# Chebyshev source rows: 392 gathers in the second pass, or rows carried in edge order through the layers

## The diff under test

The scores stage also stores the source nodes' rows in edge order (`x_src`). The last hop adds the rows' own product with `dense0` and the residual to its sums, norms them and stores them in edge order (`src[0]`); a small fix pass corrects the runs that cross partitions. The four rounds carry these rows as a third kind of chunk, 28 for each round, and `r3` joins them into new rows of `x2` at `NP` and behind. The 56 node joins of the last round move from `r3` to `r4`, which writes them to a table of its own, `x2_plain`, masked to nodes without incoming edges; `x2` is cleared in `r3`, and `r4` puts the edge rows either at the node or, where the node has outgoing edges, at the row of its last one. The first Chebyshev pass reads both tables and adds them, and no longer stores `v0`; the second reads the source rows of `x2` in order, transposes and multiplies them itself (`ps_own`) in place of the 392 fetches of `c_own`. Some index tables move from the second Chebyshev pass to `r4`, and four barriers are added.

```diff
+    t.x_src = dram("x_src", [TILES // CT, P, CT * D])
...
+                    sp.dma_start(t.x_src[bass.ds(i * 2 + u, 1)].rearrange("o p (c d) -> p (o c) d", c=CT),
+                                 got[:, u, :, 0:D]).then_inc(kept[u], 16)
...
                 def _(ago):
+                    if rows_too:
+                        for i, u in ago(0):
+                            wait(sp, xt_done, order(i, u) - 1)
+                            sp.sem_inc(sp_passed, 1)
+                            sp.dma_start(xs[:, u % 2].rearrange("p c d -> p (c d)"),
+                                         t.x_src[bass.ds(order(i, u), 1)].rearrange("o p e -> p (o e)")).then_inc(xs_in[u], 16)
...
+                    if rows_too:
+                        for i, u in ago(NORM):
+                            sp.wait_ge(v_ready[u], i + 1)
+                            sp.sem_inc(sp_passed, 1)
+                            sp.dma_start(t.g_rows.rearrange("(p j) w -> p j w", p=P)[:, bass.ds(order(i, u) * CT, CT), :],
+                                         v[:, u % 2]).then_inc(v_kept[u], 16)
+                        for i, u in ago(NORM + 1):
+                            sp.wait_ge(y1_ready[u], i + 1)
+                            sp.sem_inc(sp_passed, 1)
+                            sp.dma_start(t.src[0].rearrange("(p j) w -> p j w", p=P)[:, bass.ds(order(i, u) * CT, CT), :],
+                                         y1[:, u % 2]).then_inc(y1_kept[u], 16)
                     if not nodes:
...
+                if rows_too:
+                    for i, u in ago(NORM):
+                        dve.wait_ge(root_ready[u], i + 1)
+                        nc.vector.reciprocal(stat[:, u % 2, 3, :], stat[:, u % 2, 2, :]).then_inc(inv_ready[u], 1)
+                        dve.wait_ge(inv_ready[u], i + 1)
+                        dve.wait_ge(v_ready[u], i + 1)
+                        past(dve, y1_kept, i, u, 2, 16)
+                        nc.vector.scalar_tensor_tensor(y1[:, u % 2], v[:, u % 2], 1.0, stat[:, u % 2, 3, :].unsqueeze(2).to_broadcast([P, CT, D]),
+                                                       ALU.mult, ALU.mult).then_inc(y1_ready[u], 1)
+            if rows_too:
+                nc.vector.tensor_copy(t.tail[:, 0:D], out[:, 1, CT - 1, 0:D])
 
...
+                    if rows_too:
+                        act.wait_ge(xt_done, order(i, u) + 1)
+                        past(act, x_product, i, u, 2)
+                        nc.scalar.copy(xt[:, u % 2, 0:3 * P], ps_x[:, 0:3 * P])
+                        nc.scalar.copy(xt[0:D, u % 2, 3 * P:], ps_x[0:D, 3 * P:]).then_inc(xt_read, 1)
+                if rows_too:
+                    for i, u in ago(KEEP):
+                        act.wait_ge(x_product[u], i + 1)
+                        past(act, v_kept, i, u, 2, 16)
+                        past(act, y1_ready, i, u, 2)
+                        nc.scalar.copy(v[:, u % 2].rearrange("p c d -> p (c d)"), ps_o[:, u % 2, 0:CT * D]).then_inc(v_ready[u], 1)
+                        past(act, summed, i, u, 2)
+                        nc.scalar.activation(sq[:, u % 2].rearrange("p c d -> p (c d)"), ps_o[:, u % 2, 0:CT * D], ACT.Square).then_inc(sq_ready[u], 1)
...
+            if rows_too:
+                pe.wait_ge(blank, 1)
+
+                @staged(pe, ROUNDS, RING, 1)
+                def _(ago):
+                    for i, u in ago(0):
+                        pe.wait_ge(*chained(i, u))
+                        wait(pe, rt_read, order(i, u))
+                        for m in range(C):
+                            for c in range(CT):
+                                ins = nc.tensor.transpose(ps_rt[:, m, c // 4, c % 4 * P:(c % 4 + 1) * P],
+                                                          acc[:, u % 2, c, m * P:(m + 1) * P], t.ident[:])
+                        ins.then_inc(rt_done, 1)
+                        pe.wait_ge(xs_in[u], (i + 1) * 16)
+                        wait(pe, xt_read, order(i, u))
+                        for n in range(3):
+                            nc.tensor.transpose(ps_x[:, n * P:(n + 1) * P], xs[:, u % 2, 2 * n:2 * n + 2, :].rearrange("p c d -> p (c d)"), t.ident[:])
+                        nc.tensor.transpose(ps_x[0:D, 3 * P:], xs[:, u % 2, CT - 1, :], t.ident[:]).then_inc(xt_done, 1)
+                    for i, u in ago(1):
+                        pe.wait_ge(out_ready[u], i + 1)
+                        pe.wait_ge(xt_read, order(i, u) + 1)
+                        for n in range(3):
+                            nc.tensor.matmul(ps_o[:, u % 2, n * P:(n + 1) * P], xt[:, u % 2, n * P:(n + 1) * P], t.dense0[:],
+                                             start=False, stop=True, skip_group_check=True)
+                        nc.tensor.matmul(ps_o[:, u % 2, 3 * P:CT * D], xt[0:D, u % 2, 3 * P:], t.dense0[0:D, 0:D],
+                                         start=False, stop=True, skip_group_check=True).then_inc(x_product[u], 1)
+                    for i, u in ago(0):
+                        past(pe, out_ready, i, u, 2)
+                        past(pe, v_ready, i, u, 2)
+                        past(pe, sq_ready, i, u, 2)
+                        nc.tensor.matmul(ps_o[:, u % 2, 0:CT * D], t.ones3[:], nothing[:], start=True, stop=False, skip_group_check=True)
+                        pe.wait_ge(rt_read, order(i, u) + 1)
+                        for c in range(CT):
+                            for m in range(C):
+                                ins = nc.tensor.matmul(ps_o[:, u % 2, c * D:(c + 1) * D], rt[:, m, c * P:(c + 1) * P], t.wo_c[:, m, :],
+                                                       start=False, stop=m == C - 1, skip_group_check=True)
...
+    recycle(nc)
+    rows_fix(nc, t, "x1_fix", t.src[0], 0)
...
                             nc.vector.tensor_copy(y[:, u, :, D], t.dis[:, at])
-                            ins = nc.vector.tensor_copy(y[:, u, :, D + 1], t.dinv[:, at])
+                            nc.vector.tensor_copy(y[:, u, :, D + 1], t.dinv[:, at])
+                            ins = nc.vector.tensor_copy(y[:, u, :, D + 2], t.row_of[:, at])
...
+            nc.vector.tensor_scalar(t.no_in[:], tmp[:, 2, :], -1.0, 1.0, ALU.mult, ALU.add)
+            c.link(nc.vector.tensor_scalar(last_out[:, 1, :], last_out[:, 0, :], NONE, None, ALU.is_lt))
+            c.link(nc.vector.scalar_tensor_tensor(last_out[:, 0, :], last_out[:, 0, :], float(NP), tmp[:, 3, :], ALU.add, ALU.subtract))
+            c.link(nc.vector.tensor_tensor(last_out[:, 0, :], last_out[:, 0, :], last_out[:, 1, :], ALU.mult))
+            c.link(nc.vector.tensor_tensor(t.row_of[:], last_out[:, 0, :], tmp[:, 3, :], ALU.add))
...
-def round_pass(nc, t, name, first_chunk, chunks, tkind, table, own, nps, nkind, n_in, n_out, t_out):
...
+def round_pass(nc, t, name, first_chunk, chunks, tkind, table, own, nkind, by_node, by_source, t_out, clear=None):
+
+
+
+    (nn, n_in, n_out), (ns, s_in, s_out) = by_node, by_source
+    nps = nn + ns
     steps, units = chunks // 2, 2 * (nps + 1)
-    first, tjoin, njoin = tkind == "first", tkind == "join", nps > 0 and nkind == "join"
+    first, tjoin, njoin = tkind == "first", tkind == "join", nkind == "join"
...
+                                            in_=yt[:, s, c, :], in_offset=None, bounds_check=NP + EP - 1,
                                             oob_is_err=False).then_inc(put_done[s], 16)
 
-            for j in range(chunks + 1):
+            lag = 3 if tjoin else 0
+            for j in range(chunks + lag):
                 if j < chunks:
                     gather(j)
-                if tjoin and j > 0:
-                    scatter(j - 1)
+                if tjoin and j >= lag:
+                    scatter(j - lag)
             if tjoin:
                 for s in range(2):
...
                     s = sub(u)
+                    if of_source(u) and clear is not None:
+                        sp.dma_start(nodes_of(clear, i * 2 + s), blank[:]).then_inc(blanked, 16)
                     if not is_t(u):
-                        after(sp, turned, *n_back(i, u, 4))
+                        after(sp, turned, *n_back(i, u, IN))
                         sp.sem_inc(sp_passed, 1)
-                        sp.dma_start(in0[:, n_slot(u)], nodes(n_in, i, u, D)).then_inc(in0_ok[u], 16)
+                        given = sources(s_in, i, u, D) if of_source(u) else nodes(n_in, i, u, D)
+                        sp.dma_start(in0[:, n_slot(u)], given).then_inc(in0_ok[u], 16)
...
-                        source = edges(t.own_t, i, sub(u), D) if is_t(u) else nodes(t.own1, i, u, D)
-                        sp.dma_start(x1[:, slot(u)], source).then_inc(x1_ok[u], 16)
+                        source = (edges(t.own_t, i, sub(u), D) if is_t(u) else
+                                  sources(t.src[0], i, u, D) if of_source(u) else nodes(t.own1, i, u, D))
+                        sp.dma_start(x1[:, j_slot(u)], source).then_inc(x1_ok[u], 16)
...
                         sp.wait_ge(y_ready[u], i + 1)
```

(122 more changed lines are left out.)

195 lines of the change are left out of this document (126 added, 69 removed).

## What the kernel has to compute

```python
x = _layernorm(x + _L0_gnn_ref(x, ...))                          # attention, 5 hops over 4 heads, then W_o
x = _layernorm(x + _L1_gnn_ref(x, edge_index, W, b, gamma, beta, 4))   # 4 rounds
x = _layernorm(x + _L2_gnn_ref(x, edge_index, edge_weight, W, bias))   # Chebyshev, K = 3
x = _layernorm(x + _L3_gnn_ref(x, edge_index, ...))              # gin: sum of relu(h[src]), batch norm, W2

# _L1: one of four rounds (every node has a loop of its own)
h = x @ W
agg = segment_sum(h[src] * norm[:, None], dst) + b
x = layernorm(agg) * gamma + beta

# _L2
w = -dinv[row] * edge_weight * dinv[col]
prop = lambda t: segment_sum(w[:, None] * t[col], row)
Tx1 = prop(x)
out = x @ W[0] + Tx1 @ W[1] + (2.0 * prop(Tx1) - x) @ W[2] + bias
```

## Where the time went without the edit

| | us |
|---|---|
| time, median of 3 | 11939.54 (11934.17 to 11954.9) |
| span of the profiled execution | 11926.9 |
| GpSimd (POOL) busy | 7982.4 (67%) |
| VectorE (DVE) busy | 6264.4 (53%) |
| TensorE (PE) busy | 5189.3 (44%) |
| ScalarE (ACT) busy | 2458.7 (21%) |

### Its profile

The page is one execution under the profiler, slowest core; times in us unless marked ns, Lnnn a source line. Parts: engine busy times, 40 slices in busy tenths (PEclk is TensorE's granted clock), DMA queues, the critical chain, the costliest instruction groups (busy, mean ns, idle before and its releaser), DMA issues. The chain is left out here.

```text
span 11926.9 us, 102357 instructions
## 1 busy us (share of the span) xinstructions
PE 5189.3 (44%) x22423; PEld 3589.6 (30%) x22423; DVE 6264.4 (53%) x12751; ACT 2458.7 (21%) x4317; POOL 7982.4 (67%) x7869
## 2 busy tenths in 40 slices
PE   1719994000000244445655778833335422222245
PEld 1403221000000244444444556622224322222234
DVE  8931114887878544465555669933336533321127
ACT  0102221022222211122322333310003211000035
POOL 0767776776767677754766766567767677777730
PEclk9959997555555555576776777755555555555578
DMA  2412222554545211176654656622229833311148
GB/s 107 163 22 57 57 57 55 192 161 149 164 150 165 89 41 41 38 249 198 166 158 155 197 177 194 191 67 57 57 59 323 236 65 65 63 48 46 45 157 248
DMA packets 1247797, 1471.21 MB, mean 123 GB/s; under 512 B 843713, under 2 KB 948738, under 8 KB 1244410
## 3 DMA queue, kind: packets, MB, share of 16 engines
q1 hardware_dynamic: 951992, 1127.40, 29.9%
q0 software_dynamic: 277328, 269.94, 10.7%
q10 hardware_dynamic: 18290, 72.03, 1.5%
HBM read 830.95 MB, written 772.36 MB: 134 GB/s over the span
## 5 line engine op out<-in xcount | busy, mean ns | idle before, releaser
L2550 POOL DMA_INDIRECT r_got<-state,comb_src x1176 | 1209.8, 1029 | 454.9 <-issue 350.4
L330 POOL DMA_INDIRECT payload_or_bias_rows<-payload,place x784 | 885.2, 1129 | 587.4 <-POOLq L522 259.7
L1339 POOL DMA_INDIRECT hop_got<-edges_b,next_col x784 | 788.7, 1006 | 272.0 <-issue 238.5
L1339 POOL DMA_INDIRECT hop_got<-edges_a,next_col x784 | 782.1, 998 | 269.1 <-issue 238.4
L1588 PE MATMUL hop_ps_into<-hop_out,span_s 128*128 128x256 f32 (+1 forms) x10 | 5.6, 662 | 1966.6 <-DVE hop_out L1480 1965.8
L1528 ACT COPY hop_got<-hop_zeros 128x1792 f32<-128x1792 f32 x224 | 377.4, 1685 | 1508.7 <-DVE hop_ps_msg L1431 1099.0
L1588 PEld LDWEIGHTS hop_ps_into<-hop_out,span_s 128*128 128x128 f32 x10 | 2.5, 311 | 1969.1 <-DVE hop_out L1480 1968.1
L1480 DVE SCALAR_TENSOR_TENSOR hop_out<-hop_out,hop_runs_now,hop_ps_msg 128x256 f32<-128x256 f32 x1176 | 565.4, 481 | 51.0
L1351 POOL DMA_INDIRECT sum<-hop_out,put_s x392 | 432.3, 1103 | 119.5 <-issue 119.5
L2687 DVE TENSOR_REDUCE r_stat<-r_sq 128x14 f32<-128x896 f32 x196 | 211.9, 1081 | 567.8 <-ACT r_sq L2857 567.4
L2558 POOL DMA_INDIRECT x<-r_yt,put_t x392 | 403.8, 1030 | 146.6 <-issue 118.8
(11 more groups left out here) (727 smaller groups left out, 16895.6 us busy)
## 6 DMA issues: line engine op xcount, KB each, us to landing
edges_a<-hop_out SPq DMA_DIRECT2D x112, 896.0 KB
edges_b<-hop_out SPq DMA_DIRECT2D x112, 896.0 KB
hop_side<-x_dst SPq DMA_DIRECT2D x280, 224.0 KB, 4.0
r_in<-state SPq DMA_DIRECT2D x112, 448.0 KB, 4.9
x_and_sums<-c_y SPq DMA_DIRECT2D x56, 896.0 KB, 6.1
bn_in<-x_and_sums SPq DMA_DIRECT2D x56, 896.0 KB, 4.8
r_own<-state SPq DMA_DIRECT2D x84, 448.0 KB, 5.3
g_rows<-r_gx SPq DMA_DIRECT2D x84, 448.0 KB, 3.0
```

Source lines behind the costliest of these rows:

```text
L330: nc.gpsimd.indirect_dma_start(out=rows[:, n, :], out_offset=None, in_=t.pay, in_offset=bass.IndirectOffsetOnAxis(t.place[:, k, n:n + 1], ...
L1339: pool.indirect_dma_start(out=got[:, u, c, :], out_offset=None, in_=table, in_offset=at, bounds_check=EP - 1, oob_is_err=False).then_inc(g ...
L2550: pool.indirect_dma_start(out=got[:, n, c - b * CT, :], out_offset=None, in_=table, in_offset=bass.IndirectOffsetOnAxis(idx[:, at + c:at + ...
```

## A guess before measuring

GpSimd's fetches were taken to bound the second Chebyshev pass, VectorE round 3; minus 600 us there and plus 170 given back elsewhere led to 11,510 us, range 11,400 to 11,640, faster by over 0.2% at 0.95.

## On the chip

The edit saved 3.2% of the run time.

The changed kernel took 11566.49 us, median of four runs from 11542.93 to 11567.32, against 11941.57 us for the kernel before: a ratio of 0.9678, 95% interval 0.9664 to 0.9692.

What follows compares the result with a forecast made beforehand.

Steps and rivals of the forecast that it cites:

- two stages: Second Chebyshev pass, minus 435 us, and round 3, minus 165 us: together minus 600 us.
- Round 3: Round 3: bound by VectorE, which loses some 210 of about 700 us; then 392 fetches bound it near 535: minus 165.
- The second pass: Second Chebyshev pass: 392 GpSimd fetches go, about 500 us of fetching stays, TensorE close behind; 550 us, minus 435.
- Round 2: Round 2: TensorE, 78% busy for 84 chunks, comes level with the fetches at 112: plus 55 us.
- Round 4: Round 4: takes the 56 node joins under its 784 fetches, VectorE a third busy: plus 25 us.
- Round 1, the hop and the rest: Round 1's halves plus 30 us together; last hop, first Chebyshev pass, wider rows, fix pass and barriers plus 60.

## Afterwards

### Why the prediction came out right, and where it was off

The time, 11,566 us, lies in the range of 11,400 to 11,640 and 56 us above the likeliest case of 11,510. The forecast was minus 600 us from two stages and plus 170 that the added work gives back. The two stages gave 501 us, the work of the change gave back 94 in sum, and 47 more came from the sort, whose instructions the change leaves as they are: two errors of about 100 and 76 us partly cancelled, so that the total lies so close is in part luck.

The main cause of the measured gain is that the 392 fetches of the source rows left the second Chebyshev pass, in which GpSimd had issued 784 fetches without a break: the pass went from 1023.6 to 675.3 us, minus 348.3, where the whole lost 361.5 us between the profiled executions. Round 3, minus 152.8, is the other gain; losses elsewhere took back 140 us.

- **The second pass, minus 435 forecast, minus 348 measured.** This is the step that failed. It said that the remaining fetches would set the pace, about 9 us for a group of seven tiles, with TensorE close behind. TensorE's need was put right: 72 busy us in 100 at 11.37 us a group is 8.2 us, for 5.0 before and 3.4 estimated on top. But neither engine set the pace. In a group of 11.37 us, VectorE waits 2.8 us for the load of the messages that the first pass kept (c_sides), and that load stands in SyncE's program behind two stores, one of which waits for the sums at the end of VectorE's turn before. The wait had been hidden: before, VectorE waited for the fetches far longer, 487.9 us in 51 groups or 9.6 us each. With the stores issued one group later and nothing else the pass took 555.8 us, where 550 was forecast, and the whole 0.9565 of the kernel before. With the source rows' own product, TensorE's added work, left out the pass took 674.9 us, the same as with it. The Trainium skill, page "DMA: Bandwidth & Descriptors", section "Rules for kernel authors", says to issue a DMA early and wait for its semaphore late; the run with later stores agrees, by 119.5 us in this pass, though there it is the stores that had to move.
- **Round 3, minus 165 forecast, minus 153 measured.** VectorE was the limit at 91 busy us in 100; with 28 source joins in place of 56 node joins GpSimd issues at the full rate again, 76.33 in 100, and its 392 fetches are the limit. Mechanism and size hold.
- **Round 2, plus 55 forecast, plus 89 measured.** The forecast put TensorE level with the fetches by its busy time alone. It did not become the limit by that: it is busy 482 us of the stage's 630, or 77%; before it was 399 of 541, or 74%. What changed is that GpSimd waits 62 us in a stretch of 540 for VectorE's sums, where it waited 1.2 us in 480 before, while VectorE waits 104 us for ScalarE's squares, and TensorE 65 us for VectorE's rows of two chunks before, whose bank the next product needs, and 43 us for VectorE's sums. That a ring of these waits costs the time is read from the trace; which link of it costs the 34 us beyond the forecast was not tried.
- **Round 4, plus 25 forecast, minus 36 measured.** The sign was wrong. The 56 node joins did fit under the fetches, at no cost. The change also puts a chunk's rows three chunks after fetching them instead of one, so GpSimd no longer waits for rows: 27.8 us of such waits, most of the 36, are gone. This was in the diff and was not read as a gain. The order of VectorE's work in this round changed as well, and no run has the later puts alone, so that they ended these waits is argued and not shown.
- **Round 1, the hop and the rest, plus 90 forecast, plus 41 measured.** Round 1 took 1050.7 us against 1050.6, although it has 98 chunks in each half for 70; the hop with its fix pass, degrees and dense pass plus 20, the first Chebyshev pass plus 21. In round 1 and in the last hop itself (1071.3 us against 1070.8) GpSimd issues without a break, and the added work of the others was free. In the first Chebyshev pass it issues without a break too, but its 392 fetches took 412.2 us in place of 391.3, and that is the whole of the plus 21. With the sort's tables moved and nothing else, in the kernel before, the same fetches took 404.4 us, so not all of it need be the change's; the cause stays open.
- **The sort, not forecast, plus 47.** No instruction there changed its work. In the profiled execution of the changed kernel GpSimd's fetches beside VectorE's one-hots took 1.36 us each, in that of the kernel before 1.04 us. Two other kernels with the same sort stage as the changed one had 1.04 us. Moving the sort's tables as the change does gave 1.36 us in the profiled execution of the kernel before, but a time of 1.0008 (0.999 to 1.0025) over ten runs. So this part of the difference does not follow from the tables' place alone; whether the change makes the slow way more frequent is not shown. Without it the profiled execution would have been some 47 us shorter, near 11,518 us.

### What to carry to other kernels

When the engine that sets a stage's pace loses half its work, do not stop at the next busiest engine: go round the ring of the longest dependence, with the queue's program order and the time to landing of each load in it, since waits that were hidden come out. A store that waits for a result should not stand ahead of a load that the next result needs. Work added to engines beside a stream of fetches that never breaks can be free, as in round 1, where 98 chunks in place of 70 cost 0.1 us; in round 2, where 112 in place of 84 broke the stream, it cost 89 us, with no engine above 80% busy.

### What the runs showed of the hardware that was not expected

The same sort stage ran in two ways: a fetch of GpSimd beside VectorE's f16 one-hots (the comparisons by which keys are counted) took 1042 to 1044 ns in the profiled executions of three kernels and 1360 to 1362 ns in those of two, which makes about 50 us of the whole. Three of the five, two fast and one slow, have the same instructions there and their tables at the same place. When the fetch is slow, VectorE is a little faster: 235 one-hots of each kind in 100 us against 228. The Trainium skill, page "SBUF — State Buffer", section "SBUF: two separate sides", says that VectorE and GpSimd share a pair of ports under an exclusive lock and that GpSimd can't write a DMA's descriptors while a VectorE operation in a two-port mode holds it. The traces agree in so far as one engine gains where the other loses; whether the lock is the cause, and what sets the one way or the other, no run here shows.
